# A second softmax normalised behind its turn, and norms that take their factors in the turn

## The chip, the cores and the metric

One Trainium2 chip, all 8 cores, each working alone on 8 of the 64 sequences. The metric is the device time of the slowest core in microseconds (us). A core has a matrix engine (TensorE, here PE; PEld is its loading of weights), a vector engine (VectorE, DVE), an activation engine (ScalarE, ACT), a general engine (GpSimd, POOL) and a queue engine for transfers (SyncE, SP). Each runs its own list of instructions in order; semaphores let one wait for another.

## What is computed

Three transformer layers of 8 heads over 128 tokens of 256 features, then one cross attention of 16 heads. In a layer queries and keys are the same projection, and the scores go through two softmaxes: the first one's suffix sums, weighted with the distance of the keys, give a decay factor for the scores, and the second softmax runs over the scores times that factor.

```python
sc = jax.nn.softmax(jnp.where(damb, scores, NEG), axis=-1) * smb * damb
distcum, disttot = jnp.cumsum(sc, axis=-1), jnp.sum(sc, axis=-1, keepdims=True)
dist = jnp.sqrt(jnp.clip((disttot - distcum) * pos, 0.0, None))
te = jnp.clip(jnp.exp(dist * gamma), 1e-05, 100000.0)
scores = jax.nn.softmax(jnp.where(damb, jnp.where(smb, scores * te, NEG), NEG), axis=-1)
if zero_pad:
    scores = scores.at[:, :, 0, :].set(0.0)
return jnp.einsum('bhqk,bhkd->bhqd', scores, v)
...
y = transformer_layer(1, qa, qa, qa, True, P(0))
x = transformer_layer(1, q, q, q, False, P(1))
x = transformer_layer(0, x, x, y, True, P(2))
```

A layer ends with a projection, a residual sum and a layer norm; layers 0 and 2 (apply_pos) add a block of two products through 1024 hidden features and a second norm. The cross attention takes its queries from x and its keys and values from the first input, with a plain softmax, a projection, a residual sum and a norm.

## The kernel before

A core's 8 sequences are 4 groups of 2. The softmax work of a group falls into units: a layer has two, each of 4 heads on both sequences (24 units in all), and the cross attention has four, each of 8 heads on one sequence (16). Everything is held in fp32, and most fp32 matmuls show as two records in the trace.

The order of the work is written out by hand for every engine: TENSOR_PLAN, SCALAR_PLAN, VECTOR_PLAN and POOL_PLAN list steps as group.kind.arguments, each engine walks its own list, and the waits are worked out from the positions in the lists. BANKS gives each general step one of four PSUM banks. A warm step runs matmuls on an idle tile, with no use for the result.

A layer unit goes like this. PE makes the scores (L873, with the mask as a first matmul, L859). DVE takes the negated row maximum (max1, L1224). ACT makes the first exponentials head by head, each with its sum (exp1, L1085). DVE runs the suffix scan (L1233) and scales it with the distances (L1246); ACT turns that into the factor with Ln, Exp, Exp (L1115 to L1125); DVE multiplies it with the scores (scores2, L1259); POOL adds the mask of later keys (select, L1398); DVE takes the maximum (max2, L1267). Then exp2: ACT makes eight exponentials with their sums, in place (L1085). PE turns the unit in two halves (pt, L897; L901 in the cross attention), ACT or DVE copies each out of PSUM (L615). Meanwhile DVE takes the reciprocal of the sums (recip, L1273), POOL spreads it over a 128-wide tile (widen, L1415 and L1417), and in att PE turns that tile (L915 two turns, L931 one) and multiplies values with probabilities in four column groups of 32 (L919, L926; L936). ACT copies the turned reciprocals (spread, L1137) and DVE multiplies (L620). A cross unit has one softmax, with its exponentials read from the scores (exp1 again).

A norm is sums on DVE (residual, statistics, then a pass that subtracts the mean and multiplies by the gain, L1311), dev on POOL (variance to the power -0.5, L1427) and tok on DVE (times rstd plus bias, L1325). PE turns the tokens (turn, L955) and ACT or DVE copies them (L622). There are two places for norms and one for the tokens of the feed-forward blocks' inputs.

## Time and profile before

| | us |
|---|---|
| time, median of 3 runs | 385.81 (385.75 to 386.07) |
| the profiled execution's own time | 386.0 |
| its span, first to last instruction, slowest core | 384.3 |
| spans of the 8 cores | 380.9 to 384.3 |

A profile is one execution. Busy time is what an engine spent inside instructions; its share of the span is an average over stretches with different limits. A matmul's recorded duration reaches into the next one's, as PE works them as a pipeline, so distances from start to start tell its pace. The granted clock of PE is given as a share of 2.4 GHz.

### The profile page before, as it was taken

Reading aid. Unit: us, or ns where it says so; the run is one execution under the profiler, and the core shown is the slowest. Engines: PE = TensorE matmul, PEld = TensorE weight load, DVE = VectorE, ACT = ScalarE, POOL = GpSimd, SP = SyncE. Lnnn points to the kernel's source line nnn. Section 1 sums busy time; section 2 is a strip of 40 time slices with the busy share of each in tenths; the row PEclk is TensorE's granted clock in tenths of the full one; section 3 lists DMA queues with packets and bytes.
Section 4 is the critical chain, followed back from the end, with each engine's and each line's share of the span. In section 5 each row is a group of like instructions: output and inputs, shape, how many; then the busy total and the mean of one; then the engine's idle time right before and its main releaser. Section 6 shows DMA issues by size and latency. Waiting matters only on the chain.

```text
span 384.3 us, 10051 instructions; the slowest of 8 cores (380.9 to 384.3 us)
## 1 busy us (share of the span) xinstructions
PE 364.1 (95%) x3544; PEld 276.8 (72%) x3544; DVE 341.9 (89%) x888; ACT 310.6 (81%) x1269; POOL 107.5 (28%) x236
## 2 busy tenths in 40 slices
PE   8599799999999999999999999999999999999992
PEld 4476476787778778866778788788778866787561
DVE  3789989999999999999999999899999888717883
ACT  4179989899999969889999999967878798274780
POOL 4003031323422061343211352330623242103421
PEclk9799989999999999999999999999999999999999
DMA  2899961040000100000000200000000000000001
GB/s 69 180 230 204 333 214 37 3 96 3 2 3 3 53 17 29 1 3 2 3 2 3 84 1 2 2 4 2 0 29 3 0 2 2 2 1 2 1 29 55
DMA packets 7756, 16.36 MB, mean 43 GB/s; under 512 B 3138, under 2 KB 3710, under 8 KB 6940
## 3 DMA queue, kind: packets, MB, share of 16 engines
q1 hardware_dynamic: 7004, 15.10, 13.8%
q10 hardware_dynamic: 704, 0.64, 0.8%
q8 instruction: 28, 0.46, 0.5%
q14 instruction: 20, 0.16, 0.1%
HBM read 14.66 MB, written 1.07 MB: 41 GB/s over the span
## 4 chain that ended last, share of the span: by engine, by line
PE 48%; DVE 37%; ACT 7%; issue 4%; DMA 1%; POOL 1%; SPq 0%; DVEq 0%; POOLq 0%; ACTq 0%
PE gen_ps L827 12%; DVE X L1246 7%; PE gen_ps L997 6%; PE gen_ps L947 5%; DVE E L1233 4%; PE gen_ps L835 4%; PE gen_ps L901 3%; PE scores_ps L883 3%; ACT X L1085 3%; DVE tok L1325 3%; DVE X L1259 3%; PE scores_ps L873 3%; DVE nm L1224 2%; DVE res L1298 2%; ACT E L1085 2%
## 5 line engine op out<-in xcount | busy, mean ns | idle before, releaser
L1085 ACT ACTIVATE X<-X,nm 128x128 f32<-128x128 f32 x192 | 69.2, 371 | 7.9 <-DVE nm L1268 7.7
L1085 ACT ACTIVATE E<-scores_ps,nm 128x128 f32<-128x128 f32 x192 | 67.3, 377 | 9.2 <-DVE nm L1224 9.0
L1398 POOL TENSOR_TENSOR X<-X,later_keys 128x256 f32<-128x256 f32 x48 | 35.3, 757 | 106.0 <-DVE X L1259 106.0
L827 PE MATMUL gen_ps<-f_buf,up_w 128*128 128x256 f32 x256 | 58.5, 382 | 0.2 <-DVE f_buf L622 0.2
L997 PE MATMUL gen_ps<-down_w,hidden 128*128 128x256 f32 x256 | 57.9, 380 | 0.0
L1224 DVE TENSOR_REDUCE nm<-scores_ps 128x8 f32<-128x1024 f32 x40 | 48.4, 1213 | 5.5 <-PE scores_ps L873 3.9
L827 PEld LDWEIGHTS gen_ps<-f_buf,up_w 128*128 128x128 f32 x256 | 47.4, 190 | 7.9 <-issue 1.1
L997 PEld LDWEIGHTS gen_ps<-down_w,hidden 128*128 128x128 f32 x256 | 47.7, 190 | 6.9 <-DVE hidden L652 0.2
L1246 DVE SCALAR_TENSOR_TENSOR X<-E,rz,pos_f 128x128 f32<-128x128 f32 x192 | 47.2, 315 | 0.7
L1085 ACT ACTIVATE XX<-scores_ps,nm 128x128 f32<-128x128 f32 x128 | 45.1, 393 | 3.1 <-DVE nm L1224 2.1
L1085 ACT ACTIVATION_READ_ACCUMULATOR E<-scores_ps,nm 128x1 f32 x192 | 41.7, 217 | 0.0
L1233 DVE TENSOR_TENSOR_SCAN E<-chain,E 128x768 f32<-128x768 bf16 x24 | 40.9, 1704 | 0.0
L1085 ACT ACTIVATION_READ_ACCUMULATOR X<-X,nm 128x1 f32 x192 | 37.8, 197 | 0.0
L1415 POOL TENSOR_SCALAR rz_wide<-rz 128x128 f32<-128x128 f32 x40 | 13.7, 356 | 68.0 <-DVE rz L1273 64.8
L1085 ACT ACTIVATION_READ_ACCUMULATOR XX<-scores_ps,nm 128x1 f32 x128 | 29.7, 232 | 0.0
L873 PE MATMUL scores_ps<-k_f 32*64 32x128 f32 x768 | 28.2, 286 | 0.7 <-DVE k_f L634 0.7
L1115 ACT ACTIVATE X<-X,root_floor 128x768 f32<-128x768 f32 x24 | 22.9, 954 | 5.6 <-DVE X L1246 5.4
L873 PEld LDWEIGHTS scores_ps<-k_f 32*64 32x64 f32 x768 | 22.1, 139 | 6.4 <-issue 5.4
L615 ACT COPY probs_f<-gen_ps 128x384 f32<-128x384 f32 (+1 forms) x41 | 21.1, 529 | 5.5 <-PE gen_ps L901 3.5
L947 PE MATMUL gen_ps<-small_w,att_f 128*128 128x256 f32 x96 | 24.6, 386 | 0.9 <-issue 0.7
L1259 DVE SCALAR_TENSOR_TENSOR X<-X,scores_ps 128x512 f32<-128x512 f32 (+1 forms) x48 | 24.2, 546 | 0.9 <-ACT X L1125 0.9
L615 DVE COPY probs_f<-gen_ps 128x384 f32<-128x384 f32 (+1 forms) x39 | 23.4, 605 | 0.8 <-PE gen_ps L901 0.3
(141 smaller groups left out, 759.4 us busy)
## 6 DMA issues: line engine op xcount, KB each, us to landing
up_w<-in_up SPq DMA_DIRECT2D x2, 1024.0 KB, 11.1
down_w<-in_down SPq DMA_DIRECT2D x2, 1024.0 KB, 13.2
small_w<-in_small_w SPq DMA_DIRECT2D x3, 512.0 KB, 10.6
norms<-in_norms SPq DMA_DIRECT2D x1, 1536.0 KB, 12.0
small_w<-in_small_w SPq DMA_DIRECT2D x1, 1280.0 KB, 8.1
ctx_f<-in_ctx_f SPq DMA_DIRECT2D x4, 256.0 KB, 3.4
x_f<-in_x_f SPq DMA_DIRECT2D x4, 256.0 KB, 3.5
ctx_t<-in_ctx_t SPq DMA_DIRECT2D x4, 256.0 KB, 5.7
```

The costliest lines, as they stand in the source:

```text
L615: last = copy(probs_f[:, P_SLOT[g, u], half * n:(half + 1) * n], ps[:, 0:n])
L827: mm = nc.tensor.matmul(ps[:, i * T:(i + 1) * T], w[:, k, c * P:(c + 1) * P], src[:, k, :], start=(k == 0), stop=(k == C - 1))
L873: mm = nc.tensor.matmul(out[halves[b], bank * BANK + at:bank * BANK + at + S], k[head, c, first:first + HALF], k[head, c, b * S:(b + 1) * ...
L947: nc.tensor.matmul(out, att[:, c, b, :], w[:, c, :], start=(c == 0), stop=False)
L997: nc.tensor.matmul(out, hidden[:, f, b * S:(b + 1) * S], down_w[l][:, f, :], start=(f == 0), stop=False)
L1085: a = nc.scalar.activation(dst[:, to:to + n], src[:, at:at + n], ACT.Exp, bias=minus_max[:, h:h + 1], accum_out=sums[:, h:h + 1])
L1115: nc.scalar.activation(x, x, ACT.Ln, bias=root_floor[:, :]).then_inc(ln_done, 1)
L1224: nc.vector.tensor_reduce(nm1[:, UNIT[g, u], :], unit_heads(scores_ps[SLOT[g, u]][:, :]), AX_X, ALU.max, negate=True).then_inc(max1_done, 1)
L1233: nc.vector.tensor_tensor_scan(e, chain[FIRST_KEY_MASK[l]][:, ::-1], e, 0.0, ALU.mult, ALU.add).then_inc(scan_done, 1)
L1246: ins = nc.vector.scalar_tensor_tensor(out=X[:, p, first:first + n], in0=E[:, E_SLOT[g, u], first + 1:first + n + 1], scalar=rz1[:, UNIT[g ...
L1259: ins = nc.vector.scalar_tensor_tensor(out=part, in0=part, scalar=1e-5, in1=scored[:, :, early, 0:HALF if early else S], op0=ALU.max, op1= ...
L1398: ins = nc.gpsimd.tensor_tensor(part, part, later, ALU.add)
```

## The change

- The second softmax's exponentials are no longer made before the turn. A new step subtracts the maximum: sub on DVE for a layer unit, two instructions in place; xsub on DVE for a cross unit, two instructions from PSUM to SBUF. PE turns the differences, and ACT alone copies them out of PSUM, now with Exp (80 halves; before, ACT copied 41 and DVE 39).
- The sums over keys are made by PE in att: matmuls of the exponentials with columns of ones (z_ones, pair_ones), 16 for a layer unit and 8 for a cross unit, ahead of the value matmuls, in the place in PSUM that the turned reciprocals had. The turns L915 and L931 go, and so do recip on DVE and widen on POOL. spread on ACT is Ln and then Exp(-x) in place of a copy; in layer 2 a small copy clears the first query.
- Inner norms: DVE stops after the statistics. The tokens are made in one pass, on ACT for 18 of 20 (with a shift, minus mean times rstd, that POOL makes in dev) and on DVE for 2. Gain and bias of the norm are applied on the copy behind the turn, as scale and bias of two halves. Where the tokens are a residual later, POOL multiplies them by the gain in place once PE has turned them (gain, 16 steps), and the bias is added to the row biases of the residual's product (fold).
- Tokens of the feed-forward blocks' inputs have two places, norms three. The early values (dup) are copied by ACT in 9 of 12 cases, the rest by DVE. Two small loads bring the rows of the norm biases.
- All plans and BANKS are written anew. Scores stay one step for each unit. The warm matmuls behind the first 13 go from 43 to 32.

```diff
+NORM_SLOTS = 3
...
-TOKEN_SLOTS = {(0, 1): 1, (1, 1): 2, (2, 2): 2, (0, 2): 2}
+TOKEN_SLOTS = {(0, 1): 2, (1, 1): 2, (2, 2): 2, (0, 2): 2}
...
 TENSOR_PLAN = """
-    0.k.0 0.warm.1.7 0.scores.0.1 0.scores.0.0 0.v.1 0.v.0 0.k.1 1.k.0 1.warm.1.3 0.vx 0.kx 0.scores.1.0 0.fold
-    2.warm.1.4 0.scores.1.1 0.pt.0.1.0 0.pt.0.1.1 3.warm.0.13 0.pt.0.0.0 4.warm.0.3 0.pt.0.0.1 1.k.1 0.att.0.1
...
+    0.k.0 0.warm.1.4 0.scores.0.1 0.scores.0.0 0.k.1 1.warm.0.8 1.k.0 0.v.1 0.v.0 0.scores.1.1 0.fold 0.vx 0.pt.0.1.0
+    0.pt.0.1.1 0.scores.1.0 0.att.0.1 3.warm.0.13 0.pt.0.0.0 0.pt.0.0.1 4.warm.2.7 0.att.0.0 1.v.0 0.o.0 1.k.1
+    1.scores.0.0 0.kx 0.turn.0.1 0.pt.1.1.0 0.pt.1.1.1 1.scores.0.1 0.up.0.2 0.pt.1.0.0 0.pt.1.0.1 0.up.0.1 0.up.0.3
...
+    0.max1.0.1 0.padding 0.max1.0.0 0.dist.0.1 0.x.0.1 0.dist.0.0 0.scores2.0.1 0.x.0.0 0.max2.0.1 0.max1.1.1
+    0.sub.0.1 0.scores2.0.0 0.fold 0.max2.0.0 0.max1.1.0 0.sub.0.0 0.dist.1.1 0.att.0.1 0.x.1.1 0.dist.1.0 0.att.0.0
...
+    0.select.0.1 0.select.0.0 0.select.1.1 0.dev.0.1 0.select.1.0 0.gain.0.1 1.select.0.0 1.select.0.1 0.dev.1.1
+    0.diag.3.1.0 1.select.1.0 0.dev.0.2 1.select.1.1 1.dev.0.1 0.gain.1.1 0.select.2.0 0.select.2.1 1.gain.0.1
...
                 n = CHAIN // 2 if is_layer(u) else BANK
-                last = copy(probs_f[:, P_SLOT[g, u], half * n:(half + 1) * n], ps[:, 0:n])
+                dst = probs_f[:, P_SLOT[g, u], half * n:(half + 1) * n]
+                last = nc.scalar.activation(dst, ps[:, 0:n], ACT.Exp)
...
-                last = copy(turned(g, *step[1:]).rearrange("p c n -> p (c n)"), ps[:, :])
+                n = norm_row(*step[1:])
+                for c in range(C):
+                    src, dst = ps[:, c * T:(c + 1) * T], turned(g, *step[1:])[:, c, :]
+                    gain, bias = (norm_cols[:, i, n, c:c + 1] for i in range(2))
+                    if vector:
+                        last = nc.vector.tensor_scalar(dst, src, gain, bias, ALU.mult, ALU.add)
+                    else:
+                        last = nc.scalar.activation(dst, src, ACT.Identity, bias=bias, scale=gain)
...
+        def minus_max(eng, ops, table, g, u):
+
+            eng.wait_ge(max2_done, max2_order.upto(g, ("max2", u)))
+            x, heads = X[:, X_SLOT[g, u], :], nm2[:, UNIT[g, u], :].rearrange("p (j e) -> p e j", e=2)
+            for early, (part, n) in enumerate(((late_part(x), S), (early_part(x), HALF))):
+                ins = ops.tensor_tensor(part, part, heads[:, early].unsqueeze(2).to_broadcast([P, 4, n]), ALU.add)
+            ins.then_inc(sub_done[table is POOL], 1)
...
             def probs_turn(ps, g, u, half):
 
-                if half == 0:
-                    pe.wait_ge(probs_half, probs_order.upto(g, ("exp2" if is_layer(u) else "exp1", u)))
+                if half == 0 and not is_layer(u):
+                    pe.wait_ge(probs_half, xsub_order.upto(g, ("xsub", u)))
                 else:
...
-                pe.wait_ge(wide_done, wide_order.upto(g, ("widen", u)))
-                wide, probs = rz_wide[:, W_SLOT[g, u], :], probs_f[:, P_SLOT[g, u], :]
+                probs = probs_f[:, P_SLOT[g, u], :]
                 if is_layer(u):
                     l, pair = u
-                    by_pool = (g, ("dup", l)) in dup_order[True].index
-                    spread_to = ps[:, G * S:2 * G * S].rearrange("p (b e s) -> p e b s", b=G, e=2)
-                    for early in range(2):
-                        nc.tensor.transpose(spread_to[:, 1 - early], wide[:, early * P:(early + 1) * P], ident[:, :])
+                    by_act = (g, ("dup", l)) in dup_order[True].index
+                    for b in range(G):
+                        for early in range(2):
+                            for j in range(4):
+                                first = (j // 2) * C * (S + HALF) + (C * S if early else (j % 2) * S) + b * HALF
+                                column = z_ones[:, 1 + j % 2 if early else 0, :]
+                                nc.tensor.matmul(ps[j * DK:(j + 1) * DK, (G + b) * S + (1 - early) * HALF:(G + b + 1) * S - early * HALF],
+                                                 column, probs[:, first:first + HALF], start=True, stop=True)
...
-                    nc.tensor.transpose(ps[:, S:2 * S], wide[:, 0:P], ident[:, :])
+                    for e in range(2):
+                        for pair in range(4):
+                            h = 2 * pair + e
+                            nc.tensor.matmul(ps[pair * 32:(pair + 1) * 32, S:2 * S], pair_ones[:, e, :],
+                                             probs[:, h * S:(h + 1) * S], start=(e == 0), stop=(e == 1))
...
-            def exp2(g, u):
-                n = UNIT[g, u]
-                act.wait_ge(max2_done, max2_order.upto(g, ("max2", u)))
-                x = X[:, X_SLOT[g, u], :]
-                exps(x, nm2[:, n, :], x, z2[:, n, :], exp2_done, probs_half, earlier_keys)
+            def act_tokens(g, l, which):
+
+                i = NORM_SLOT[g, l, which]
+                act.wait_ge(shift_done, shift_order.upto(g, ("dev", l, which)))
+                reader = replaced_token_reader(g, (l, which))
+                if reader is not None:
+                    act.wait_ge(moments_done, 2 * sums_order.upto(*reader))
+                for b in range(G):
+                    a = nc.scalar.activation(norm_out(g, l, which)[:, b, :], res[:, i, b, :], ACT.Identity,
+                                             bias=shift[:, i, b:b + 1], scale=rstd[:, i, b:b + 1])
+                a.then_inc(tok_done[True], 1)
 
             def spread(g, u):
 
                 ps, _ = take(act, g, ("att", u))
                 dst, n = att_of(u)
-                nc.scalar.copy(dst, ps[:, n:2 * n]).then_inc(spread_done, 1)
+                nc.scalar.activation(dst, ps[:, n:2 * n], ACT.Ln).then_inc(z_logs, 1)
+                act.wait_ge(z_logs, spread_order.upto(g, ("spread", u)))
+                if u[0] != 2:
+                    nc.scalar.activation(dst, dst, ACT.Exp, scale=-1.0).then_inc(spread_done, 1)
+                    return
+                queries = dst.rearrange("p (b s) -> p b s", b=G)
+                nc.scalar.activation(queries[:, :, 1:S], queries[:, :, 1:S], ACT.Exp, scale=-1.0)
+                nc.scalar.copy(queries[:, :, 0], idle[:, 0:G]).then_inc(spread_done, 1)
...
+            def minus_max_cross(g, u):
+
+                wait_turned(dve, g, u)
+                dve.wait_ge(max1_done, max1_order.upto(g, ("max1", u)))
+                slot, half = SLOT[g, u], UW // 2
+                for i, done in enumerate((probs_half, scores_free[slot])):
+                    part = slice(i * half, (i + 1) * half)
+                    heads = nm1[:, UNIT[g, u], i * UH // 2:(i + 1) * UH // 2].unsqueeze(2).to_broadcast([P, UH // 2, S])
+                    nc.vector.tensor_tensor(unit_heads(XX[:, X_SLOT[g, u], part]), unit_heads(scores_ps[slot][:, part]), heads,
+                                            ALU.add).then_inc(done, 1)
...
-            def recip(g, u):
-                n = UNIT[g, u]
-                exponentials_done(dve, g, u)
-                nc.vector.reciprocal(rz2[:, n, :], z2[:, n, :]).then_inc(rz2_done, 1)
-
             def fold(g):
 
                 ps, free = take(dve, g, ("fold",))
-                dve.wait_ge(rows_in, 16)
+                dve.wait_ge(rows_in, 16 * 3)
                 ins = nc.vector.tensor_tensor(rows[:, :], rows[:, :], ps[0:ROWS, 0:D], ALU.add)
                 ins.then_inc(free, 1)
                 read_out(dve, g, ("fold",))
+                link(nc.vector.tensor_tensor(rows[:, :], rows[:, :], norm_rows, ALU.add))
...
-                last = sums_order.last(*event, 2)
+                last = sums_order.last(*event, NORM_SLOTS)
                 if last is not None:
-                    dve.wait_ge(tok_done, tok_order.upto(last[0], ("tok",) + last[1][1:]))
+                    wait_tokens(dve, last[0], *last[1][1:])
                 ps, free = take(dve, g, step)
                 if which == 1 and l < 2:
                     wait_loaded(dve, g, ("ctx_t", "x_t")[l])
+                else:
+                    dve.wait_ge(gain_done, gain_order.upto(g, ("gain",) + ((l, 1) if which == 2 else (l - 1, 1 if l == 2 else 2))))
...
+                if l < L:
+                    return
...
+                if (g, ("tok", l, which)) in tok_order[True].index:
+                    pool.wait_ge(rstd_done, n)
+                    for b in range(G):
+                        ins = nc.gpsimd.tensor_scalar(shift[:, i, b:b + 1], moments[:, i, b, 0:1], rstd[:, i, b:b + 1], -1.0,
+                                                      ALU.mult, ALU.mult)
+                    ins.then_inc(shift_done, 1)
+
+
+            def gain(g, l, which):
+
+                if once("gains"):
+                    pool.wait_ge(norms_in, 16)
+                take(pool, g, ("turn", l, which))
+                tokens = norm_out(g, l, which)
+                nc.gpsimd.tensor_tensor(tokens, tokens, norm_g[:, norm_row(l, which), :].unsqueeze(1).to_broadcast([P, G, D]),
+                                        ALU.mult).then_inc(gain_done, 1)
```

## Rows read from the trace of the kernel before

**Rows 1.** The page, part 1: busy us (share of the span), instructions
```profile
PE 364.1 (95%) x3544; PEld 276.8 (72%) x3544; DVE 341.9 (89%) x888; ACT 310.6 (81%) x1269; POOL 107.5 (28%) x236
```
**Rows 2.** Stretches: length; PE, PEld, DVE, ACT, POOL busy (instructions); PE clock; DMA share; GB/s
```profile
0.00:60.00 60.00, 51.47 (x443) 33.55 (x443) 48.10 (x128) 43.19 (x165) 13.68 (x42) 0.91 0.74 202
60.00:130.00 70.00, 67.45 (x745) 52.97 (x746) 69.86 (x181) 66.92 (x273) 19.17 (x38) 1.00 0.06 15
130.00:250.00 120.00, 118.56 (x1185) 94.14 (x1188) 117.16 (x301) 110.22 (x448) 38.67 (x74) 1.00 0.05 16
250.00:370.00 120.00, 119.79 (x1101) 91.36 (x1095) 98.84 (x257) 86.52 (x373) 33.05 (x76) 1.00 0.02 6
```
**Rows 3.** Chain of work that ended last: start us, us, what; a long run
```profile
262.50 6.91 PE gen_ps L827 x32
```
**Rows 4.** Time line of PE: start, us, line, out<-in, tile, shape, count; first and last
```profile
0.99 4.34 PE L1005 MATMUL gen_ps<-idle 128*64 128x512 bf16 x13 [0.99 <-POOL idle L1357]
...
377.48 0.27 PE L822 MATMUL gen_ps<-row_bias,ones 128*128 128x256 bf16 x1
```
**Rows 5.** Groups by line: out<-in, tile, shape, count | busy us, mean ns | idle before
```profile
L1005 PE MATMUL gen_ps<-idle 128*64 128x512 bf16 x56 | 14.9, 411 | 1.0 <-POOL idle L1357 1.0
```
**Rows 6.** Time line of PE at 251 to 256 us: two layer units' attention
```profile
250.89 0.41 PE L926 MATMUL gen_ps<-probs_f,v_low 128*32 128x64 f32 x16
251.22 0.44 PE L915 MATMUL gen_ps<-ident,rz_wide 128*128 128x128 f32 x2
251.59 0.43 PE L919 MATMUL gen_ps<-probs_f,v_t 128*32 128x64 f32 x16
...
254.84 0.60 PE L955 MATMUL gen_ps<-ident,tok 128*128 128x128 f32 x4
255.28 0.38 PE L915 MATMUL gen_ps<-ident,rz_wide 128*128 128x128 f32 x2
255.59 0.43 PE L919 MATMUL gen_ps<-probs_f,v_t 128*32 128x64 f32 x16
255.84 0.41 PE L926 MATMUL gen_ps<-probs_f,v_low 128*32 128x64 f32 x16
```
**Rows 7.** Time line of PE at 354 to 361 us: cross attention units
```profile
354.55 0.60 PE L901 MATMUL gen_ps<-ident,XX 128*128 128x128 f32 x4
354.99 0.27 PE L931 MATMUL gen_ps<-ident,rz_wide 128*128 128x128 f32 x1
355.19 0.64 PE L936 MATMUL gen_ps<-probs_f,xv_t 128*32 128x128 f32 x16
355.77 0.41 PE L863 MATMUL scores_ps<-pad_bias,ones 64*64 64x512 bf16 x4
...
360.46 0.33 PE L931 MATMUL gen_ps<-ident,rz_wide 128*128 128x128 f32 x1
360.72 0.64 PE L936 MATMUL gen_ps<-probs_f,xv_t 128*32 128x128 f32 x16
```
**Rows 8.** The page, part 5, groups of ACT
```profile
L1085 ACT ACTIVATE X<-X,nm 128x128 f32<-128x128 f32 x192 | 69.2, 371 | 7.9 <-DVE nm L1268 7.7
L1085 ACT ACTIVATE XX<-scores_ps,nm 128x128 f32<-128x128 f32 x128 | 45.1, 393 | 3.1 <-DVE nm L1224 2.1
```
**Rows 9.** Groups by line, DVE
```profile
L615 DVE COPY probs_f<-gen_ps 128x384 f32<-128x384 f32 (+1 forms) x39 | 23.4, 605 | 0.8 <-PE gen_ps L901 0.3
L1259 DVE SCALAR_TENSOR_TENSOR X<-X,scores_ps 128x512 f32<-128x512 f32 (+1 forms) x48 | 24.2, 546 | 0.9 <-ACT X L1125 0.9
...
L1311 DVE SCALAR_TENSOR_TENSOR res<-res,moments,norms 128x256 f32<-128x256 f32 x48 | 20.8, 475 | 0.0
```
**Rows 10.** The page, part 5, a group of POOL
```profile
L1398 POOL TENSOR_TENSOR X<-X,later_keys 128x256 f32<-128x256 f32 x48 | 35.3, 757 | 106.0 <-DVE X L1259 106.0
```

More of the change, by code:

```diff
@@ L197 @@
+    2.dev.3.1 3.dev.3.1
 """
@@ L316, in token_slots, with replaced_token_reader @@
 def token_slots(*places):
-    order = Order(VECTOR, "tok", chosen=lambda g, step: step[1:] in places)
+    order = Order(TOKENS, "tok", chosen=lambda g, step: step[1:] in places)
     return {(g,) + step[1:]: slot for (g, step), slot in order.slots(TOKEN_SLOTS[places[0]]).items()}
+TOKEN_READERS = {(0, 1): ("sums", 0, 2), (2, 1): ("sums", 2, 2), (1, 1): ("sums", 2, 1), (2, 2): ("sums", 3, 1)}
+def replaced_token_reader(g, place):
+    places = next(places for places in TOKEN_BUFFERS if place in places)
+    if places[0] not in TOKEN_READERS:
+        return None
+    order = Order(TOKENS, "tok", chosen=lambda n, step: step[1:] in places)
+    last = order.last(g, ("tok",) + place, TOKEN_SLOTS[places[0]])
+    return last and (last[0], TOKEN_READERS[last[1][1:]])
 NORM_OUT_SLOT = {place: slot for places in TOKEN_BUFFERS for place, slot in token_slots(*places).items()}
@@ L328 @@
 Q_SLOT = {g: slot for (g, step), slot in Order(TENSOR, "q").slots(Q_SLOTS).items()}
+gain_order = Order(POOL, "gain")
+shift_order = Order(POOL, "dev", chosen=lambda g, step: (g, ("tok",) + step[1:]) in Order(SCALAR, "tok").index)
+scaled_order = Order(VECTOR, "sums", chosen=lambda g, step: step[1] == L)
+tok_order = {by_act: Order(SCALAR if by_act else VECTOR, "tok") for by_act in (True, False)}
 out_order = Order(VECTOR, "tok", chosen=lambda g, step: step[1] == L)
@@ L605, in read @@
                 wait_loaded(eng, g, "pad_mask")
-            if kind in ("k", "up") and once(("cols", vector)):
+            if kind in ("k", "up", "turn") and once(("cols", vector)):
                 eng.wait_ge(dve_ready, 1)
@@ L770, in setup @@
                 sp.dma_start(rows[:, :], t["rows"]).then_inc(rows_in, 16)
+                for first, n in ((0, 3), (4, 1)):
+                    sp.dma_start(norm_rows[first:first + n, :], t["norms"][NORMS + 1 + first:NORMS + 1 + first + n]
+                                 ).then_inc(rows_in, 16)
                 for bank in range(2):
@@ L1363, in _ @@
             nc.gpsimd.iota(iota_i[:, :], [[-1, S]], base=0, channel_multiplier=1).then_inc(iota_ready, 1)
-            for tile, value in ((root_floor, ROOT_FLOOR), (neg_half, -0.5), (keep_row, 1.0), (first_query, 1.0)):
+            for tile, value in ((root_floor, ROOT_FLOOR), (neg_half, -0.5), (first_query, 1.0)):
                 nc.gpsimd.memset(tile[:, :], value)
+            nc.gpsimd.memset(z_ones[:, 0, :], 1.0)
+            nc.gpsimd.memset(z_ones[:, 1:3, :], 0.0)
+            for e in range(2):
+                for half in range(2):
+                    nc.gpsimd.memset(pair_ones[:, e, half * XDK:(half + 1) * XDK], float(e == half))
             link(nc.gpsimd.memset(ones3[:, :], 0.0))
@@ L1370, in _ @@
             nc.gpsimd.memset(half_shift[HALF:P, 1:2], float(-HALF))
-            for first in (0, HALF):
-                link(nc.gpsimd.memset(keep_row[first:first + 1, :], 0.0))
+            for half in range(2):
+                nc.gpsimd.memset(z_ones[half * HALF:(half + 1) * HALF, 1 + half, :], 1.0)
             for first in (0, HALF):
@@ L1469 @@
     segments = [l * H + head_at(pair, j) for l in range(L) for pair in range(2) for j in range(4) for _ in range(2)]
+    inner_g, inner_b = (np.concatenate([first, np.asarray(second)[FFN_LAYERS]])
+                        for first, second in ((L0_xattn_ln1_g, L0_xattn_ln2_g), (L0_xattn_ln1_b, L0_xattn_ln2_b)))
     shared = {
```

398 lines of the change are left out of this document (188 added, 210 removed).

## The prediction

> **What bounds the kernel now.** I read the totals first. TensorE (PE) is busy 364.1 us of the 384.3 us span, VectorE (DVE) 341.9, ScalarE (ACT) 310.6 [rows 1]. All three look full, so the totals alone don't choose, and a busy PE need not be a PE at its peak. The view by stretches tells more: from 60 to 370 us PE is busy 67.45 + 118.56 + 119.79 = 305.8 of 310 us at a granted clock of 1.00 (the 2.4 GHz level), and DVE 69.86 of 70 and 117.16 of 120 in the first two of these stretches but 98.84 of 120 in the third, where ACT falls to 86.52 too [rows 2]. If DVE or ACT set the pace, PE would loosen where they are full and tighten where they have air. It has 4.2 us of idle time in 310 either way.
>
> Then I asked whether those busy matmuls run at their best pace. A matmul's own duration overlaps the next one's, so I used distances from start to start in the time line. In a long run 32 records of 128x256 take 6.91 us, 0.216 each [rows 3]. I gave every group of matmuls the shortest distance that its kind shows (423 merged groups of the 3544 records, the first at 0.99 us and the last ending at 377.75) [rows 4]. Their sum is 341.7 us, 12.0 of it matmuls on an idle tile that nothing reads (56 of them) [rows 5]. The other 42.6 us of the span are gaps and stretched matmuls: 11.0 up to 20 us (start, the mask's transfer, the slow clock), 7.2 between 20 and 60, 16.4 between 60 and 370, 1.5 behind that, and 6.5 after the last matmul, for the closing norm and the store. So PE at its peak is the bound, and DVE and ACT set only the gaps.
>
> **The change, part by part.**
>
> *The sums of the second softmax move to PE.* Before, ACT's accumulator gave them, DVE took the reciprocal, POOL widened it and PE turned the wide tile: two turns for a unit of the three layers (24 units), one for a unit of the cross attention (16). Now matmuls with columns of ones make the sums: 16 of 64 columns for a layer unit, 8 of 128 for a cross unit, in the same four column groups as the value matmuls and each recorded twice, as those are. Their price thus lies in the trace. Sixteen records of 64 columns (L919) take 0.25 us from start to start, so 32 take 0.50; sixteen of 128 columns (L936) take 0.58 [rows 6, 7]. What goes: a single turn costs 0.11 in a run (four in 0.44) [rows 7], so 0.21 for two. The pair took 0.31 behind a full-width group and 0.37 behind a column-tiled one, a cross turn 0.20 and 0.26 [rows 6, 7]; the part above 0.11 each is the change to column tiles, which the new matmuls need as well when they follow a full-width group (14 of 24 and 9 of 16 places). Taken: 14 x (0.50 - 0.21) + 10 x (0.50 - 0.37) + 9 x (0.58 - 0.11) + 7 x (0.58 - 0.26) = 4.1 + 1.3 + 4.2 + 2.2 = 11.8 us more PE work. The bounds: 24 x 0.13 + 16 x 0.32 = 8.2 if every place saves the whole distance, 24 x 0.29 + 16 x 0.47 = 14.5 if none does. I take the value between because the places divide so in the old order. Nothing covers this: PE has no idle time to put it in.
>
> The Trainium skill's page TensorEngine Tiling (Array Packing), Key Properties, says that different tiles can load and multiply in parallel. Four-fold overlap would make the sixteen records cost about what the turns cost, an estimate from that page, and the sum would then be some 10 us lower; the measured distances of the same matmuls do not show that overlap.
>
> *Warm-up matmuls.* 43 behind the first 13 become 32; 11 x 0.21 (12.0 / 56) = 2.4 us less.
>
> *Exponentials.* ACT loses the eight exponentials with read-out of each second softmax (69.2 us of X and 45.1 of XX, the read-outs beside them) [rows 8]. It gains all copies of the turned scores, now as exponentials, a Ln and an Exp for each spread, 18 token passes and 9 value copies. ACT ends far below PE; no time of its own is saved, only gaps.
>
> *DVE.* It loses 39 copies of turned scores (23.4 us), the scaling pass of the 20 inner norms (40 of 48 instructions of 20.8, so 17.3) and 18 of 20 inner token passes, of the scaling pass's shape (36 x 0.433 = 15.6). It gains two subtractions per layer unit, of the size of L1259's pair (24.2 us for 24 pairs), and two of 128x512 per cross unit, 16 x 2 x 0.73 = 23 at L1259's rate per element [rows 9]. Net about -9, and reciprocals and value copies make it a little more. That is relief, but a modest one.
>
> *What the relief is worth.* Only gaps can go. In 250 to 370, where DVE and ACT have the air that the change gives them everywhere, PE's gaps were 4.3 us in 120 by the same start-to-start sum; in the best thirty, 130 to 160, 0.6. At 0.036 us per us the 310 us from 60 to 370 would have 11.2 instead of 16.4: 5.2 saved (bounds 9.9 saved at the best stretch's rate, 5 lost). Of the 7.2 between 20 and 60 I take 1.0 off: there DVE works through max, scan, distance and subtraction one after another, and the new plan's fewer warm-ups already count the shorter wait (bounds 3.6 saved, 1 lost). The last unit's spread has one more ACT pass, 0.36 by the like passes [rows 8]: 0.4 lost behind the last value matmul.
>
> *Waits that are added.* POOL multiplies 16 token tiles by the norm's gain, after PE has turned them; a select or a variance step queued behind waits along, and DVE waits for the gain before the next residual sum. The first half of a unit's turns waits for the whole subtraction instead of four exponentials. Three norm places and two token places lift older waits. I cost these at zero in the forecast because POOL's selects now sit idle 106 us before DVE lets them go [rows 10], and PE's queue holds other units' work; without that cover they are the third rival. The turn's factors ride on its copy. Two small bias loads queue on SP ahead of the layer-2 masks, whose use is far off: zero.
>
> **The sum.** PE's work 341.7 + 11.8 - 2.4 = 351.1; gaps 42.6 - 5.2 - 1.0 + 0.4 = 36.8; span 387.9. The profiled run took 386.0 with a span of 384.3, so 1.7 lie around it, and it is 0.2 above the median 385.81: 387.9 + 1.5 = 389.4 us, 0.9% slower.
>
> **Rivals.**
> 1. *Relief closes the gaps* (faster). With ACT near half load and DVE at four fifths, the new order packs PE as in the best stretch. Gaps 16.4 to 6.5, 7.2 to 3.6, the sums at their low price: 341.7 + 8.2 - 2.4 + (42.6 - 9.9 - 3.6 + 0.4) = 377.0, so 378.5. For it: DVE is full in the early and middle stretches. Against: PE is full there as well. Chance 0.25.
> 2. *PE has headroom after all and DVE is the bound* (faster). Weight loads are busy 276.8 us, 72% [rows 1]; if that were PE's true load, the added matmuls would be free and the span would follow DVE's 9 to 10 us: 384.3 - 10 + 1.5 = 375.8. Against it stands the steady pace of 0.216 us over whole runs [rows 3]. Chance 0.05.
> The Trainium skill's Perfetto Trace Analysis, Identifying the Most-Contended Engine, says just this: matmul busy time misleads, weight-load share and MFU show the headroom. By that rule the result is this rival's; the start-to-start distances speak against it here.
> 3. *POOL's queue becomes the wait* (slower still). A gain is 512 wide on POOL, twice a select's 0.757 us [rows 10], so 1.5 us, plus its wait for PE's turn. If 6 of 16 hold back a select or a variance step while PE has nothing else, 9 us: 398.4. It decides from the point where POOL's idle time before selects is gone. Chance 0.12.
> 4. *Added matmuls and closed gaps cancel*: 385.0 to 386.6. Chance 0.13.
> That the exponentials would still be paid in full can hardly be: the instructions are gone from ACT's list.
>
> **Chances and range.** The forecast has 0.45, for some 387 to 395. A measurement here can tell about 0.2% from no change. Faster 0.25 + 0.05 = 0.30, same 0.13, slower 0.45 + 0.12 = 0.57. The range 378.5 to 398 leaves out rival 2, what goes below rival 1's own figure and half of rival 3, under 0.2. The forecast's own range is 386 to 395.
>
> **What would show it.** In the new profile, the sums' matmuls should stand at 0.5 and 0.58 us per unit before the value matmuls, PE's busy time should stay near full from 60 to 370, ACT should fall under 220 us and DVE to 312 to 335, and the chain that ends last should shift from DVE to PE. I am wrong if the sums' matmuls overlap better than the value matmuls, if PE's gaps shrink by 10 us or more, or if PE shows waits on POOL's tiles.

## The result, and the profile after the change

The changed kernel takes 392.02 us at the median (390.27 to 393.44, four runs) where the kernel before took 385.78 (385.38 to 386.07, four runs) on the same chip: ratio 1.016, 95% interval 1.012 to 1.020. That is 1.6% slower; the forecast was 389.4. The profiled execution is the quickest of the four, 390.27 us with a span of 388.5, and 1.8 us lie around it. Later runs were made on two more chips; runs with one die at a lower clock are left out of the times below, which on the second of these chips leaves the kernel before one run in each set (389.27 and 389.84 us), so variants of the changed kernel are compared there with the changed kernel of the same set.

Totals of the page of the changed kernel (part 1), and the shares of the chain that ended last (part 4), and then the same shares of the kernel before:

```profile
PE 365.2 (94%) x4493; PEld 285.2 (73%) x4493; DVE 331.0 (85%) x790; ACT 268.3 (69%) x797; POOL 126.5 (33%) x229
...
PE 51%; DVE 24%; ACT 10%; POOL 6%; issue 5%; DMA 3%; POOLq 0%; DVEq 0%; ACTq 0%
```

```profile
PE 48%; DVE 37%; ACT 7%; issue 4%; DMA 1%; POOL 1%; SPq 0%; DVEq 0%; POOLq 0%; ACTq 0%
```

Against [rows 1], DVE lost 10.9 us of work and ACT 42.3, POOL gained 19. PE's busy time rose by only 1.1 although it has 949 more records. The last chain, which ran through POOL for 1% before, now does so for 6%.

The same stretches as [rows 2] (length; PE, PEld, DVE, ACT, POOL busy with instructions; PE clock; DMA share; GB/s), changed kernel:

```profile
0.00:60.00 60.00, 53.10 (x515) 35.24 (x515) 49.23 (x125) 42.65 (x132) 14.91 (x46) 0.94 0.67 192
60.00:130.00 70.00, 67.86 (x989) 55.77 (x988) 67.73 (x167) 64.12 (x201) 21.02 (x31) 1.00 0.09 27
130.00:250.00 120.00, 115.60 (x1535) 93.52 (x1537) 114.12 (x264) 90.68 (x281) 46.32 (x73) 1.00 0.03 10
250.00:370.00 120.00, 117.72 (x1283) 92.47 (x1283) 89.49 (x210) 63.82 (x169) 41.95 (x77) 1.00 0.01 4
```

From 60 us on every engine but POOL has more air than in [rows 2], and still PE idles more: 2.1 + 4.4 + 2.3 = 8.8 us between 60 and 370, where it was 4.2. Relief did not close PE's gaps; something new opened others.

Groups by line of the changed kernel (busy us, mean ns | idle before, and what ended it):

```profile
L1302 DVE SCALAR_TENSOR_TENSOR X<-E,rz,pos_f 128x128 f32<-128x128 f32 x192 | 51.8, 339 | 0.9
L637 ACT ACTIVATE probs_f<-gen_ps 128x384 f32<-128x384 f32 (+1 forms) x80 | 39.9, 538 | 25.1 <-PE gen_ps L941 16.0 <-PE gen_ps L937 8.7
...
L699 DVE TENSOR_TENSOR X<-X,nm 128x512 f32<-128x512 f32 (+1 forms) x48 | 28.3, 630 | 0.3
...
L1501 POOL TENSOR_TENSOR tok<-tok,norms 128x512 f32<-128x512 f32 x16 | 20.9, 1313 | 3.7 <-PE gen_ps L1002 3.7
L1317 DVE TENSOR_TENSOR XX<-scores_ps,nm 128x512 f32<-128x512 f32 x32 | 20.5, 684 | 0.8
L1173 ACT ACTIVATE tok<-res,shift,rstd 128x256 f32<-128x256 f32 x36 | 19.6, 592 | 18.3 <-POOL shift L1490 18.2
L1490 POOL TENSOR_SCALAR shift<-moments,rstd 128x1 f32<-128x1 f32 x36 | 16.8, 482 | 1.8
...
L1052 PE MATMUL gen_ps<-idle 128*64 128x512 bf16 x45 | 13.4, 455 | 1.0 <-POOL idle L1431 1.0
```

The eight exponentials with read-out per unit of [rows 8] and the copies of [rows 9] are gone; L637 makes the exponentials. New on POOL are L1501 (the gain, 16 times) and L1490 (the shift that a token pass on ACT needs, 36 times). ACT stands 18.2 us before those token passes.

Time line of PE in the changed kernel, two layer units and two cross units, to set beside [rows 6, 7]:

```profile
248.53 0.63 PE L957 MATMUL gen_ps<-probs_f,z_ones 128*32 128x64 f32 x32
248.97 0.41 PE L962 MATMUL gen_ps<-probs_f,v_t 128*32 128x64 f32 x16
249.20 0.41 PE L969 MATMUL gen_ps<-probs_f,v_low 128*32 128x64 f32 x16
...
254.10 0.65 PE L957 MATMUL gen_ps<-probs_f,z_ones 128*32 128x64 f32 x32
254.57 0.41 PE L962 MATMUL gen_ps<-probs_f,v_t 128*32 128x64 f32 x16
254.79 0.41 PE L969 MATMUL gen_ps<-probs_f,v_low 128*32 128x64 f32 x16
...
309.24 0.65 PE L977 MATMUL gen_ps<-probs_f,pair_ones 128*32 128x128 f32 x16
309.70 0.62 PE L983 MATMUL gen_ps<-probs_f,xv_t 128*32 128x128 f32 x16
310.14 0.62 PE L977 MATMUL gen_ps<-probs_f,pair_ones 128*32 128x128 f32 x16
310.57 0.62 PE L983 MATMUL gen_ps<-probs_f,xv_t 128*32 128x128 f32 x16
311.12 0.41 PE L903 MATMUL scores_ps<-pad_bias,ones 64*64 64x512 bf16 x4
```

From start to start the sums take 0.44 to 0.47 us per layer unit and 0.43 to 0.46 per cross unit, and the value matmuls behind them 0.22 to 0.23 and 0.44 to 0.55, less than the 0.25 and 0.58 of before. So the whole attention of a unit (start of its first group to start of what follows) grew little: a layer unit took 0.90 to 0.96 us and now takes 0.92 to 1.03, a cross unit took 0.78 to 0.83 and now 0.90 to 1.01, the few units with a wait inside left aside.

Waits of PE between 60 and 370 us in the changed kernel (us in total, times, longest):

```profile
PE gen_ps L1002 <- ACT tok L1173: 3.2, 5, 1.2
PE gen_ps L937 <- ACT probs_f L637: 2.4, 2, 2.1
PE gen_ps L1002 <- DVE att_f L642: 1.0, 1, 1.0
```

The largest is the turn of the tokens (L1002), waiting for ACT's token pass, which waited for POOL.

### The profile page after: what moved, and what is told of

Read it like the earlier page. It is cut to its first block, busy times and chain, and to the rows that moved or that the text cites. A ratio compares the mean times of both kernels' runs of the same rounds, so it can differ in the third digit from the quotient of the medians.

```text
span 388.5 us, 11312 instructions; the slowest of 8 cores (384.2 to 388.5 us)
## 1 busy us (share of the span) xinstructions
PE 365.2 (94%) x4493; PEld 285.2 (73%) x4493; DVE 331.0 (85%) x790; ACT 268.3 (69%) x797; POOL 126.5 (33%) x229
## 4 chain that ended last, share of the span: by engine, by line
PE 51%; DVE 24%; ACT 10%; POOL 6%; issue 5%; DMA 3%; POOLq 0%; DVEq 0%; ACTq 0%
PE gen_ps L867 12%; PE gen_ps L1044 9%; DVE X L1302 6%; PE gen_ps L994 5%; ACT E L1132 4%; PE scores_ps L913 3%; PE gen_ps L875 3%; DVE E L1289 3%; PE gen_ps L941 3%; PE scores_ps L923 3%; PE gen_ps L937 2%; DVE X L1326 2%; POOL shift L1490 2%; ACT tok L1173 2%; PE gen_ps L1002 2%
## 5 line engine op out<-in xcount | busy, mean ns | idle before, releaser
L1477 POOL TENSOR_TENSOR X<-X,later_keys 128x256 f32<-128x256 f32 x48 | 37.4, 800 | 126.3 <-DVE X L1326 126.3
L637 ACT ACTIVATE probs_f<-gen_ps 128x384 f32<-128x384 f32 (+1 forms) x80 | 39.9, 538 | 25.1 <-PE gen_ps L941 16.0
L1302 DVE SCALAR_TENSOR_TENSOR X<-E,rz,pos_f 128x128 f32<-128x128 f32 x192 | 51.8, 339 | 0.9
L1484 POOL TENSOR_TENSOR rstd<-moments,eps_col 128x2 f32<-128x2 f32 x24 | 9.4, 393 | 114.3 <-DVE moments L1373 113.9
L1132 ACT ACTIVATION_READ_ACCUMULATOR E<-scores_ps,nm 128x1 f32 x192 | 43.3, 225 | 0.0
L1173 ACT ACTIVATE tok<-res,shift,rstd 128x256 f32<-128x256 f32 x36 | 19.6, 592 | 18.3 <-POOL shift L1490 18.2
L699 DVE TENSOR_TENSOR X<-X,nm 128x512 f32<-128x512 f32 (+1 forms) x48 | 28.3, 630 | 0.3
L1363 DVE TENSOR_TENSOR res<-gen_ps,tok 128x256 f32<-128x256 f32 x32 | 12.0, 418 | 18.8 <-issue 16.5
L683 ACT ACTIVATE hidden<-gen_ps,cols 128x256 f32<-128x256 f32 x46 | 18.5, 482 | 13.3 <-PE gen_ps L867 13.3
L937 PE MATMUL gen_ps<-ident,X 128*128 128x128 f32 x144 | 21.3, 277 | 4.1 <-ACT probs_f L637 2.4
## 6 DMA issues: line engine op xcount, KB each, us to landing
down_w<-in_down SPq DMA_DIRECT2D x2, 1024.0 KB, 10.5
```

What stands on the lines that cost most here:

```text
L637: last = nc.scalar.activation(dst, ps[:, 0:n], ACT.Exp)
L937: mm = nc.tensor.transpose(ps[:, i * S:(i + 1) * S], X[:, X_SLOT[g, u], first:first + S], ident[:, :])
L1132: a = nc.scalar.activation(dst[:, to:to + S], src[:, at:at + S], ACT.Exp, bias=minus_max[:, h:h + 1], accum_out=sums[:, h:h + 1])
L1302: ins = nc.vector.scalar_tensor_tensor(out=X[:, p, first:first + n], in0=E[:, E_SLOT[g, u], first + 1:first + n + 1], scalar=rz1[:, UNIT[g ...
L1477: ins = nc.gpsimd.tensor_tensor(part, part, later, ALU.add)
```

## Experiments

They ran in three sets. Theory 1 is the forecast's: PE's own work sets the time, and relief of other engines is worth little. Its rival: DVE and ACT set the pace, and PE has headroom. Theory 2 and theory A of the later sets ask which new wait opened the gaps.

**First set** (kernel before on that chip: 388.06 us).

*The kernel before with the sums' matmuls added, and nothing removed.*

```diff
+ for b in range(G):
+     for early in range(2):
+         for j in range(4):
...
+             nc.tensor.matmul(ps[j * DK:(j + 1) * DK, ...], z_ones[:, :], probs[:, first:first + HALF], ...)
```

> The kernel before with the matmuls with ones added ahead of its turns, their result overwritten by the turns; the output stays the reference's. Theory 1 (PE is at its peak and nothing covers more work): the whole 17 to 19 us appear, 402 to 406 us. Theory 2 (PE's busy time has slack that takes it up): under 6 us, below 392.

408.88 us, ratio 1.054 (1.052 to 1.056): 20.8 us more, and above the 402 to 406 that theory 1 expected. Its totals:

```profile
PE 390.9 (96%) x4568; PEld 296.0 (73%) x4568; DVE 344.4 (85%) x888; ACT 312.9 (77%) x1269; POOL 107.0 (26%) x237
```

All of the added PE work appears in the time, as theory 1 says; a PE with 28% of headroom in its weight loads would have hidden it. Here each block stands between full-width matmuls and takes its own change of columns: 0.55 to 0.58 us from start to start, 24 and 16 of them some 23 us.

*The changed kernel without the sums:* a turn of a constant tile in their place, one or two as before. The spread is then a constant, so the attention stays unnormalised.

```diff
- nc.tensor.matmul(..., column, probs[:, first:first + HALF], start=True, stop=True)
+ nc.tensor.transpose(spread_to[:, 1 - early], all_ones[:, :], ident[:, :])
...
- nc.tensor.matmul(..., pair_ones[:, e, :], probs[:, h * S:(h + 1) * S], start=(e == 0), stop=(e == 1))
+ nc.tensor.transpose(ps[:, S:2 * S], all_ones[:, :], ident[:, :])
```

> The changed kernel with the sums left out: in the place of the matmuls with ones PE turns a constant tile of ones, two turns for a layer unit and one for a cross unit, as before the change, so the probabilities stay unnormalised. Everything else is as in the changed kernel. Theory 1 (PE's work sets the time): the sums take some 0.47 and 0.45 us from start to start in the trace of the changed kernel, 18 us in all, the turns some 11 to 12, so the time falls by 5 to 9 us, to 383 to 387 us. Theory 2 (new waits on POOL and ACT made it slower, PE has room): nothing changes beyond 1.5 us, 390.5 to 393.5.

388.55 us, ratio to before 1.001 (1.000 to 1.003). Neither expectation was met: without the sums the change brings nothing at all, where theory 1 hoped for a gain. The changed kernel was not in this set; it took 392.0, 392.3 and 392.5 in the sets it was in, so the sums are worth some 3.5 us, an estimate across chips. PE's idle time from 60 to 370 us is 11.1, higher than the 8.8 with the sums. That was the first sign that something other than PE's work was wrong.

*The kernel before with a lighter ACT:* no accumulator read-outs in the second and the cross softmax (their sums are left out, a one stands for them).

```diff
- a = nc.scalar.activation(dst, src, ACT.Exp, bias=..., accum_out=sums[:, h:h + 1])
+ kept = {"accum_out": sums[:, h:h + 1]} if overlaid else {}
+ a = nc.scalar.activation(dst, src, ACT.Exp, bias=..., **kept)
```

> The kernel before with the sums of the second softmax and of the cross softmax left out on ACT: the same exponentials, without the accumulator read-outs (67.5 us less ACT time, 320 instructions), and constant ones in place of the sums, so the probabilities stay unnormalised. PE's work is untouched. Theory 1 (relief of ACT can only close PE's gaps): 0 to 5 us faster, 381 to 386. Theory 2 (ACT and DVE set the pace): the time follows ACT's share, 12 us faster or more, below 374.

387.67 us, ratio 0.998 (0.996 to 1.000), with 26 us less on ACT (284.6). That is less than either theory expected: ACT's load alone is worth 0.2%.

*The changed kernel with sums in one pass:* the sums' matmuls read the upper 16 bits of each exponential as bf16, against bf16 ones, so that each is one record and not two.

```diff
- pair_ones, z_ones = sb(..., [P, 2, 2 * XDK]), sb(..., [P, 3, DK])
+ pair_ones, z_ones = sb(..., [P, 2, 2 * XDK], BF16), sb(..., [P, 3, DK], BF16)
+ probs_high = probs.bitcast(BF16).rearrange("p (n two) -> p n two", two=2)[:, :, 1]
- nc.tensor.matmul(..., column, probs[:, first:first + HALF], ...)
+ nc.tensor.matmul(..., column, probs_high[:, first:first + HALF], ...)
```

> The changed kernel with the sums taken over the upper 16 bits of each exponential, read as bf16 beside bf16 ones, so that each matmul of the sums is one record instead of two; the normalisation is then off by some 0.3%. Theory 1: half of the sums' records go, 7 to 10 us, 382 to 385 us, at or below the kernel before. Theory 2: within 1.5 us of the changed kernel, 390.5 to 393.5.

387.13 us, ratio 0.998 (0.996 to 1.000): level with the kernel before, and some 5 us below the changed kernel as it ran on the other chips. Neither expectation was met. PE's busy time fell by 10.5 us to 354.7, but its idle time from 60 to 370 grew from 8.8 to 15.4. So more than half of the PE time that is taken away comes back as gaps.

**Second set** (another chip).

*The changed kernel again.*

> The changed kernel once more, to have its ratio to the kernel before from more runs beside the others of this set. Both theories: 1.012 to 1.018 of before; PE idle for some 9 of the 310 us from 60 to 370.

392.31 us (390.87 to 393.11), PE idle 8.5 us from 60 to 370.

*The changed kernel with POOL's gain on one column.*

```diff
- nc.gpsimd.tensor_tensor(tokens, tokens, norm_g[...].to_broadcast([P, G, D]), ALU.mult)
+ nc.gpsimd.tensor_tensor(tokens[:, :, 0:1], tokens[:, :, 0:1], norm_g[..., 0:1]...to_broadcast([P, G, 1]), ALU.mult)
```

> The changed kernel with POOL's multiplication by the norm's gain made on one column of 512 instead of all; the other columns' gain is left out. POOL loses some 19 of its 126 us, DVE's residual sums wait less. Theory 1 (the sums' matmuls and gaps that no single queue makes set the time): unchanged against the changed kernel, ratio to before 1.012 to 1.018, PE idle 8 to 10 us from 60 to 370. Theory 2 (POOL's queue with the gains in it opens PE's new gaps, the third rival of the prediction): 4 to 6 us less, ratio to before 1.000 to 1.006, PE idle back to 4 to 5 us.

388.30 us (387.71 to 390.10), 4.0 less than the changed kernel, as theory 2 said, with PE idle for 6.5 us from 60 to 370 where it expected 4 to 5; but by another way than a queue. The waits that a queue on POOL would make did not shrink: DVE's wait for a select (L1334) is 3.1 us with the full and with the short gain, ACT's for the shift 17.6 in both, and the residual sums (L1363) wait no less. What fell is DVE's busy time, from 331.0 to 325.4. One place shows how. Time line of DVE in the changed kernel, then of POOL:

```profile
229.12 0.57 DVE L724 TENSOR_SCALAR v_low<-v_t 64x256 f32<-64x256 f32 x2
...
233.23 2.09 DVE L724 TENSOR_SCALAR v_low<-v_t 64x256 f32<-64x256 f32 x2
235.35 1.78 DVE L712 TENSOR_SCALAR xk_diag<-xk_f,head_mask 128x128 f32<-128x128 f32 x4
```

```profile
231.91 1.98 POOL L1477 TENSOR_TENSOR X<-X,later_keys 128x256 f32<-128x256 f32 x2 [5.57 <-DVE X L1326]
233.85 2.60 POOL L1501 TENSOR_TENSOR tok<-tok,norms 128x512 f32<-128x512 f32 x2
```

The same instructions with the short gain, DVE and then POOL:

```profile
231.79 1.15 DVE L724 TENSOR_SCALAR v_low<-v_t 64x256 f32<-64x256 f32 x2
232.97 0.88 DVE L712 TENSOR_SCALAR xk_diag<-xk_f,head_mask 128x128 f32<-128x128 f32 x4
```

```profile
230.47 1.98 POOL L1477 TENSOR_TENSOR X<-X,later_keys 128x256 f32<-128x256 f32 x2 [5.57 <-DVE X L1326]
232.42 0.38 POOL L1501 TENSOR_TENSOR tok<-tok,norms 128x2 f32<-128x2 f32 x2
```

Two passes that take 0.57 us by themselves take 2.09 while POOL works through a select and two gains, and the four behind them 1.78 instead of 0.88. The groups of DVE in the run with the short gain say which passes suffer:

```profile
L1302 DVE SCALAR_TENSOR_TENSOR X<-E,rz,pos_f 128x128 f32<-128x128 f32 x192 | 50.5, 334 | 0.9
L699 DVE TENSOR_TENSOR X<-X,nm 128x512 f32<-128x512 f32 (+1 forms) x48 | 25.9, 581 | 0.3
L1317 DVE TENSOR_TENSOR XX<-scores_ps,nm 128x512 f32<-128x512 f32 x32 | 20.6, 684 | 0.8
```

L699 and L1302, which read SBUF alone, lost 2.4 and 1.3 us against the changed kernel; L1317, which reads scores from PSUM, lost nothing (20.5 and 20.6). The Trainium skill's page SBUF — State Buffer, section SBUF: two separate sides, says that VectorE and GpSimd share a pair of ports by an exclusive lock, held for a whole instruction, and that a VectorE pass contends with GpSimd in a two-port mode, or with two SBUF inputs while GpSimd reads SBUF. The rows agree for L699 and L1302, which have two SBUF inputs, and for the pass with PSUM input, which is not touched (684 ns in both); L724 and L712 have one SBUF input, and no row shows their mode. That DVE's 5.6 us became 4.0 us of time fits its load of 67.7 of 70 and 114.1 of 120 us in the stretches up to 250, but the step between the two is argued: PE's idle time fell by only 2.0.

*The changed kernel without the shift:* POOL's 36 instructions go, a zero stands for the shift, so the mean stays in the inner norms.

```diff
- act.wait_ge(shift_done, ...)
+ act.wait_ge(rstd_done, ...)
...
- for b in range(G):
-     ins = nc.gpsimd.tensor_scalar(shift[:, i, b:b + 1], moments[:, i, b, 0:1], rstd[:, i, b:b + 1], -1.0, ...)
```

> The changed kernel without POOL's 36 instructions that make the mean's shift for ACT's token passes (16.8 us; a constant zero stands in their place, so the mean is left out of the inner norms). ACT waits for the variance step alone; its passes keep their size. In the changed kernel ACT stood 18.2 us before the shift in 14 places, with exponentials for PE queued behind. Theory 1 (gaps that no single wait makes): at most 1.5 us less than the changed kernel, ratio to before 1.009 to 1.018. Theory 2 (the chain variance, shift, token pass, turn opens PE's new gaps): PE idle from 60 to 370 falls from 8.8 to 5 us or less, 4 to 5 us less time, ratio to before 1.000 to 1.005.

387.28 us (386.33 to 388.02), 5.0 less than the changed kernel: theory 2, though PE idles 5.4 us from 60 to 370 and not 5 or less. ACT's wait before its token passes fell from 17.6 us to 7.5, while DVE's busy time hardly moved (331.0 to 330.1), so this is the chain and not DVE. Its last stretch:

```profile
250.00:370.00 120.00, 120.00 (x1280) 94.61 (x1276) 91.13 (x215) 65.26 (x171) 36.62 (x63) 0.98 0.02 6
```

PE's 2.5 us of idle time there are gone, and with them the wait of the turn on the token pass.

*The kernel before with a lighter ACT and a lighter DVE* (read-outs left out as above; the scaling pass of the inner norms on one column of 256, so the mean and gain are left out of the rest).

```diff
+ width = D if l == L else 1
- ins = nc.vector.scalar_tensor_tensor(out=res[:, i, b, :], in0=res[:, i, b, :], ...)
+ ins = nc.vector.scalar_tensor_tensor(out=res[:, i, b, 0:width], in0=res[:, i, b, 0:width], ...)
```

> The kernel before with both engines relieved and PE's work as it was: the accumulator read-outs of the second softmax and the cross softmax left out (ACT some 26 us less, as in the run on ACT alone) and the scaling pass of the inner norms on one column of 256 (DVE some 15 us less; the mean stays in the other columns). Order and waits are those of before. Theory 1 (PE's work is the bound, relief can only close gaps of 16 us): 380 to 386, ratio 0.985 to 0.999. Theory 2 (ACT and DVE set the pace together, PE has headroom): DVE's 15 us come off the span, under 375, ratio under 0.972.

385.5 us (384.65 and 386.39), 1.0% below the kernel before in that set (389.27). Over cores 4 to 7 alone, whose mean clock was 0.99 in both, the median span fell from 381.9 to 378.6, 0.9%. Theory 1's figure, and far from the rival's 375; DVE lost only 9.0 us (341.9 to 332.9) of the 15 expected, though. The stretches from 130 us:

```profile
130.00:250.00 120.00, 119.78 (x1255) 95.53 (x1254) 114.24 (x304) 100.82 (x341) 38.46 (x78) 0.99 0.05 16
250.00:370.00 120.00, 120.00 (x1019) 91.33 (x1018) 92.52 (x247) 74.46 (x241) 30.23 (x73) 0.97 0.02 6
```

PE is idle for 0.2 us in 240. Its gaps can be closed by relief of both engines, but that is worth about 1%; on this core the granted clock in the last stretch is 0.97.

**Third set** (the chip of the second).

*The changed kernel a third time.*

> The changed kernel beside the others of this set, for its time on the same chip. Both theories: 391 to 395.

392.49 us (391.54 to 394.89).

*Both of POOL's duties cut* (the edits of the runs with the short gain and without the shift together, leaving out what those leave out).

> The changed kernel with both of POOL's new duties cut: no shift instructions (the mean stays in the inner norms, zero in its place) and the gain on one column of 256 (the others' gain left out). Alone they gave 5.0 and 4.0 us. Theory A (two separate costs: the chain to ACT's token pass, and passes of VectorE that stand while POOL multiplies): they add, 8 to 10 us less than the changed kernel of this set, PE idle under 4 us from 60 to 370. Theory B (one and the same air on PE, filled by either, and what is filled comes back as a lower clock or the next wait): 5 to 6 us less.

383.98 us (383.86 to 384.26), 8.5 less than the changed kernel. The two effects add within the spread (4.0 + 5.0), so theory A holds. Its two later stretches:

```profile
130.00:250.00 120.00, 118.90 (x1637) 96.75 (x1635) 113.76 (x272) 94.42 (x299) 33.93 (x58) 0.99 0.04 10
250.00:370.00 120.00, 120.00 (x1284) 94.17 (x1273) 88.72 (x209) 63.71 (x161) 28.65 (x63) 0.98 0.02 6
```

PE idles 1.1 us in 240 where the changed kernel has 6.7, with the sums' matmuls still in place.

*Seven token passes on DVE, four gains later on POOL.* A complete version, meant to cut the chain without leaving anything out.

```diff
 SCALAR_PLAN: - 2.tok.0.1 2.tok.2.1 3.tok.1.1 3.tok.0.1 3.tok.0.2 3.tok.2.1 3.tok.2.2
 VECTOR_PLAN: + the same, each one step behind its sums
 POOL_PLAN:   - 1.gain.1.1 2.select.0.1        + 2.select.0.1 1.gain.1.1
              - 2.gain.0.1 0.gain.2.2 1.select.2.1   + 1.select.2.1 2.gain.0.1 0.gain.2.2
              - 1.gain.2.2 3.dev.0.2           + 3.dev.0.2 1.gain.2.2
```

> The changed kernel with seven of the eighteen token passes moved from ACT to VectorE (those where ACT stood longest before the shift; the shift of these is not made) and four gains moved behind the select or variance step that followed them on POOL. All of the computation is there. Theory A: 2 to 4 us less than the changed kernel, since POOL's chain is cut where PE waited for it. Theory B or a busier VectorE (some 5 us more on it): within 1.5 us of the changed kernel.

394.19 us (393.68 to 394.78), no better than the changed kernel (391.54 to 394.89) and 1.7 us worse at the median: theory A's figure missed, and theory B's by a little. PE's waits from 60 to 370 us:

```profile
PE gen_ps L934 <- DVE X L696: 2.6, 4, 1.0
PE gen_ps L934 <- ACT probs_f L634: 2.1, 2, 1.7
PE gen_ps L999 <- DVE tok L1387: 1.6, 2, 1.0
```

The wait on ACT's token pass is gone, but DVE carries 6.6 us more (337.7), and PE now waits for its subtraction (L696) and its tokens instead. The chain was shortened at the cost of the engine next in line.

*The same, with sums in one pass.*

> As the run with seven token passes on VectorE, and the sums' matmuls read the upper half of each exponential (one record each, as in the run with sums in one pass; all of the computation is there, with sums of cut exponentials). Theory A: the two gains add, 7 to 10 us less than the changed kernel, 382 to 386. Theory B: no more than the one pass alone gave, 5 to 7 us less.

390.98 us (390.17 to 391.73), 1.5 below the changed kernel, where theory A wanted 7 to 10 and theory B 5 to 7, as the one pass alone had seemed to give on another chip. Neither was met, and the gains do not add. None of these complete versions is clearly better than the kernel before; the changed kernel with sums in one pass comes level with it.

## Why the prediction was right, and where it was not

The sign and the size came out, 389.4 forecast and 392.0 measured, but two terms of the sum missed by 7 and 8 us in opposite directions. That the total lies within 2.6 us is luck.

**The bound.** Right for the kernel before: added PE work appears in full (20.8 us), taking 26 us from ACT is worth 0.2%, and lightening ACT and DVE together about 1%. Rival 2 falls with this. So does, for the weight-load share, what the Trainium skill's page Perfetto Trace Analysis, Identifying the Most-Contended Engine, says of headroom: weight loads at 72% were none here. In the changed kernel the bound is only half the story: cutting duties of POOL alone, with all PE work in place, gave 8.5 us.

**The sums' matmuls, +11.8 us: mis-sized, some 4.5.** Adding up the attention groups of PE from start to start, 37.0 us before and 42.7 after, gives 5.7 more; three groups of after hold some 3.1 us of waiting and two of before 1.8 of waiting and slow clock, which leaves about 4.4. The forecast took the sums at 0.50 and 0.58 us, and they take up to 0.47 and 0.46; and it left the value matmuls at their old price, though these become cheaper behind matmuls of their own form (0.22 for 0.25, 0.44 to 0.55 for 0.58). Where the same matmuls stand among full-width ones, as in the kernel before with sums added, they do cost 0.55 to 0.58. The value lies below the forecast's lower bound of 8.2, which moved the change of columns to the sums but not away from the value matmuls behind them. The condition "I am wrong if the sums' matmuls overlap better than the value matmuls" did not come true: both overlap alike. On the overlap of column tiles the prediction misread its rows. At the pace of the full-width records, 0.216 us for 256 columns [rows 3], sixteen records of 64 columns would take 0.86 us one after another and take 0.22 to 0.25; sixteen of 128 would take 1.73 and take 0.43 to 0.58. So the four column tiles do work side by side, in the old rows as in the new. This agrees with the Trainium skill's page TensorEngine Tiling (Array Packing), Key Properties, that different tiles can load and multiply in parallel. The price read from the trace already held that overlap, and no further 10 us were to be had.

**Warm-ups, -2.4.** Eleven fewer, 45 for the 56 of [rows 5], as counted.

**The gaps, -5.8 in all: wrong.** PE's work is then 341.7 + 4.4 - 2.4 = 343.7, an estimate, so 44.8 us of the profiled span of 388.5 are gaps, stretch and tail, against 42.6 before and 36.8 forecast. The step that failed is the one that cost POOL's new work at zero "because POOL's selects now sit idle 106 us": an idle engine hides a wait in its queue, but neither the length of a chain that runs through it nor what its instructions do to DVE. The forecast named the gain alone. It did not see the shift at all: two more POOL instructions behind each variance step, 16.8 us of them, ahead of ACT's token pass. Cutting these two duties gives 8.5 us. The run without them has the same PE work in a span of 382.4, which leaves 38.7 for the gaps, not far from the 36.8 that the relief alone was to leave. So the relief seems to have come about nearly as priced and to have been spent on POOL's new duties; the 343.7 is taken over from the first chip. The last unit's spread, +0.4, did not show: 6.4 us follow the last matmul, for 6.5.

**Rival 3** had the right engine and the wrong mechanism. Gains do not hold back selects: POOL sits idle 126.3 us before L1477 now, and DVE's wait for selects is the same 3.1 us with short gains. They stop DVE's SBUF passes, 4.0 us, and the shift lengthens the norm's chain, 5.0. The price of 9 us comes near the two together, but by chance: it was meant for the gains alone. **Rival 1** needed the relief without that; in the changed kernel it did not occur. **Rival 4** named 385.0 to 386.6, and no run of the changed kernel came under 390.

**What was to be seen.** Sums at 0.5 and 0.58: a little less. PE near full from 60 to 370: 301.2 of 310, less than before. DVE 312 to 335: 331.0. ACT under 220: no, 268.3; the token passes (19.6) and the exponentials on every unit (39.9) weigh more than I allowed, and the removed read-outs overlapped the exponentials (the busy time of 320 of them is 67.5 us, and ACT lost 26 without them). The chain to shift from DVE to PE: from 37% to 24% for DVE and from 48% to 51% for PE, but POOL and ACT took 6% and 10%. PE waiting on POOL's tiles: yes, by way of ACT, which was one of the signs of being wrong.

## What to carry to other kernels

When work moves to an idle engine, price two things besides its queue: the latency of the chain that now runs through it, instruction by instruction, and what its instructions do to passes on the engine beside it. Price a group of matmuls with its neighbours, since a change of column form is paid once per run of groups and moves with them. Relief of an engine that is not the bound is worth at most the gaps that it causes, here about 1%; the same air can be lost again to one short chain.

## What was not expected of the hardware

DVE and POOL hold each other up. Two 64x256 passes on DVE took 2.09 us beside POOL's gains and 0.57 alone. The other way round, small steps of POOL stand while DVE runs a suffix scan, which reads two SBUF tiles. In the changed kernel:

```profile
258.28 1.75 DVE L1289 TENSOR_TENSOR_SCAN E<-chain,E 128x768 f32<-128x768 bf16 x1
```

```profile
258.00 2.00 POOL L1490 TENSOR_SCALAR shift<-moments,rstd 128x1 f32<-128x1 f32 x2
```

The two shifts end as the scan does; the pair takes 0.50 us where nothing holds it. Three variance steps (L1484) beside a scan took 1.62 to 1.72 us, the other 21 from 0.19 to 0.36. So part of what the shift's chain costs comes from where the plan puts it beside DVE's scans; how much was not tested.

TensorE's granted clock differed a little between chips. The kernel before ran at 0.984 to 0.989 on the cores of the first chip and at 0.981 at the median on the second, and took 385.78 and 388.06 us. From 250 to 370 us it was granted 1.00 (2.4 GHz) on the first [rows 2]; its variant with a lighter ACT got 0.98 there on the second, with PE idle for 0.2 us in both; the changed kernel, with 2.3 to 2.6 us of idle time there, got 1.00 on the first and 0.98 to 0.99 on the third. Whether closing PE's last gaps lowers the clock was not tested by itself. The cost of the change did not differ: over cores 4 to 7 the median span went from 381.9 us (one run) to 387.9 on the first chip and from 381.9 to 388.1 on the third, 6 us on each.

ACT's token pass with scale and bias from tiles (128x256) takes 592 ns, where a logarithm of the same size that takes neither from a tile (L1181, from PSUM) takes 387 and an exponential from SBUF (L1184) 417.
